# Decoder layer on one core: score products shifted for batch 1, first output projection in two tiles, down weights scaled on GpSimd, VectorE reordered

### What is the reference?

```python
x = _layernorm(x + attn0(x))               # K, V rotary, A = sum cos_sim(K) * cos_sim(V); (A * Q) @ W_out
# cross attention, 16 heads of 16, masked over 512 keys
probs = softmax(clip(where(attend, q @ k.T / 4, -10000), -50, 50))
delta = rs * ((probs @ v) @ Wo.T + bo)     # rs = clip(residual_scale, 0, 0.3)
delta = (delta - mean) / sqrt(var + 1e-5) * ln_gamma + ln_beta
x = _layernorm(x + delta)
# feed-forward
g = (x @ gate_w.T) * gate_s;  u = (x @ up_w.T) * up_s
out = ((silu(g) * u) @ down_w.T) * down_s
x = _layernorm(x + out)
```

### Which lines change?

In batch 1, a unit's first score product no longer waits for both pairs of banks; the second pair is waited for one product later. Step 15's value product moves from unit 8 to unit 7. Batch 0's output projection becomes two jobs of one token tile each, in units 9 and 10, ahead of the value products of these units, where it was one job at the end of unit 9. The norms behind it on VectorE and GpSimd go tile by tile. GpSimd scales the down weights in four products of 128 x 768, and the norm's gain by the residual scale, in its list ahead of batch 1's first inverse root; VectorE's two scalings (six instructions) are gone. ScalarE's second cast of down weights moves from step 5 to step 7 of batch 1. Half of one key-value projection of batch 1 moves ahead of the first transposes of x1.

```diff
+SCORE_PAIRS = ((0, 0), (1, 0), (0, 1))
...
-    return {1: [(("delta", 0), 7)], 6: [(("x2t", 0), 2)]}.get(w, [])
+    return {6: [(("x2t", 0), 2)]}.get(w, [])
...
 def weighed_in(u):
 
+    if u in (UNITS - 1, UNITS):
+        return [2 * u - 1, 2 * u, 2 * u + 1] if u < UNITS else [2 * u]
     return [n for n in (2 * u - 1, 2 * u) if n >= 0]
...
+        if u - UNITS - 1 in range(TT):
+            jobs += [(("delta", 0, u - UNITS - 1), [7])]
...
+            def scale_down(n):
+                pool.wait_ge(loaded["col"], 16)
+                pool.wait_ge(loaded["down"], 16)
+                pool.wait_ge(loaded["late_row"], 16)
+                run = slice(DOWN_RUN * n, DOWN_RUN * (n + 1))
+                shape = [P, DOWN_RUN, D]
+                link(nc.gpsimd.tensor_tensor(
+                    down_sb[:, run], down_sb[:, run],
+                    col[:, C_US + DOWN_RUN * n:C_US + DOWN_RUN * (n + 1)].unsqueeze(2).to_broadcast(shape), ALU.mult))
+                nc.gpsimd.tensor_tensor(down_sb[:, run], down_sb[:, run],
+                                        row[:, R_DS:R_DS + D].unsqueeze(1).to_broadcast(shape),
+                                        ALU.mult).then_inc(down_scaled, 1)
+            def scale_gain():
+                pool.wait_ge(loaded["late_row"], 16)
+                pool.wait_ge(res_ready, 2)
+                nc.gpsimd.tensor_tensor(row[:, R_LG:R_LG + D], row[:, R_LG:R_LG + D],
+                                        res2[:, 0:1].to_broadcast([P, D]), ALU.mult).then_inc(lg_ready, 1)
             def x1_shifted(b):
                 pool.wait_ge(loaded["lb"], 16 * B * TT)
                 pool.wait_ge(x1_ready[b], TT)
...
             x1_shifted(0)
             pool.wait_ge(gate_high_ready, DC)
             low(gate_hl, gate_sb[:], gate_low_ready)
+            for n in range(FC // DOWN_RUN):
+                scale_down(n)
+            scale_gain()
             inverse_root(1)
             pool.wait_ge(up_high_ready, DC)
             low(up_hl, up_sb[:], up_low_ready)
             x1_shifted(1)
-            pool.wait_ge(res_ready, 2)
...
-            def after_cross(b):
+            def inverse_root_of(b, t):
                 uses[0] += 1
                 pool.wait_ge(var_ready, uses[0])
-                link(nc.gpsimd.tensor_tensor(rstd[:, b, :], var_eps[:, b, :], power[:, 0:TT], ALU.pow))
-                ins = nc.gpsimd.tensor_tensor(rstd_rs[:, b, :], rstd[:, b, :], res2[:, 0:1].to_broadcast([P, TT]),
-                                              ALU.mult)
-                ins.then_inc(rstd_ready, 1)
-            after_cross(0)
-            inverse_root(0)
+                nc.gpsimd.tensor_tensor(rstd[:, b, t:t + 1], var_eps[:, b, t:t + 1], power[:, 0:1],
+                                        ALU.pow).then_inc(rstd_ready, 1)
+            for t in range(TT):
+                for _ in ("cross", "second"):
+                    inverse_root_of(0, t)
             pool.wait_ge(down_negated, FC // DOWN_RUN)
             low(down_hl, down_sb[:], down_low_ready)
-            after_cross(1)
+            inverse_root(1)
             inverse_root(1)
             inverse_root(0)
...
                     if b == 1 and s == 5:
                         down_negative(0)
+                    if b == 1 and s == 7:
                         down_weights(1)
...
-            def scale_down(n):
-                dve.wait_ge(loaded["down"], 16)
-                for f in range(DOWN_RUN * n, DOWN_RUN * (n + 1)):
-                    last = nc.vector.scalar_tensor_tensor(out=down_sb[:, f], in0=down_sb[:, f],
-                                                          scalar=col[:, C_US + f:C_US + f + 1],
-                                                          in1=row[:, R_DS:R_DS + D], op0=ALU.mult, op1=ALU.mult)
-                last.then_inc(down_scaled, 1)
...
+            def cross_moments(t):
+                dve.wait_ge(*filled("delta", 0, t))
+                link(nc.vector.bn_stats(stats[:, 0, t, :], ps[:, bank("delta", 0, t), D * t:D * (t + 1)]))
+                link(nc.vector.bn_aggr(mean_var[:, 0, t, :], stats[:, 0, t, :]))
+                nc.vector.tensor_scalar(var_eps[:, 0, t:t + 1], mean_var[:, 0, t, 1:2], res2[:, 1:2], EPS,
+                                        ALU.mult, ALU.add).then_inc(var_ready, 1)
+                roots[0] += 1
+                root_of_tile[t] = roots[0]
+            def cross_centre(t):
+                dve.wait_ge(lg_ready, 1)
+                nc.vector.scalar_tensor_tensor(out=delta[:, t, :], in0=ps[:, bank("delta", 0, t), D * t:D * (t + 1)],
+                                               scalar=mean_var[:, 0, t, 0:1], in1=row[:, R_LG:R_LG + D],
+                                               op0=ALU.subtract, op1=ALU.mult).then_inc(*take("delta", 0, t))
+            def cross_sum(t):
+                dve.wait_ge(*taken("delta", 0, t))
+                dve.wait_ge(rstd_ready, root_of_tile[t])
+                dve.wait_ge(x1b_ready[0], 16)
+                link(nc.vector.scalar_tensor_tensor(out=delta[:, t, :], in0=delta[:, t, :], scalar=rstd[:, 0, t:t + 1],
+                                                    in1=x1b[:, t], op0=ALU.mult, op1=ALU.add))
+            def second_moments(t):
+                link(nc.vector.bn_stats(stats[:, 0, t, :], delta[:, t, :]))
+                link(nc.vector.bn_aggr(mean_var[:, 0, t, :], stats[:, 0, t, :]))
+                nc.vector.tensor_scalar(var_eps[:, 0, t:t + 1], mean_var[:, 0, t, 1:2], 1.0, EPS,
+                                        ALU.mult, ALU.add).then_inc(var_ready, 1)
+                roots[0] += 1
+                root_of_tile[t] = roots[0]
+            def second_normalise(t):
+                dve.wait_ge(rstd_ready, root_of_tile[t])
+                nc.vector.tensor_scalar(x2[:, t, :], delta[:, t, :], mean_var[:, 0, t, 0:1], rstd[:, 0, t:t + 1],
+                                        ALU.subtract, ALU.mult).then_inc(x2_ready[0], 1)
             def delta_centre(b):
+                dve.wait_ge(lg_ready, 1)
...
                         gate_rows(1)
                     if b == 0 and s == 5:
                         take_k_low(1, 0)
-                    if b == 0 and s == 6:
-                        scale_down(0)
                     if b == 0 and s == 7:
                         stream1_sum(1)
                     if b == 0 and s == 8:
...
                         split_bo()
                         v_bias(1, 2)
                     if b == 0 and s == 15:
-                        scale_down(1)
-                    if b == 1 and s == 4:
                         split_q_high(1, 1)
                         split_q_low(1, 1)
-                    if b == 1 and s == 1:
+                    if b == 1 and s == 0:
                         turn_pv(0, 1)
-                    if b == 1 and s == 2:
                         normalise_heads(0, 1)
+                        turn_heads(0, 1)
                     if b == 1 and s == 3:
-                        turn_heads(0, 1)
+                        cross_moments(0)
+                        cross_centre(0)
                     if b == 1 and s == 5:
-                        delta_moments(0)
+                        cross_sum(0)
+                        second_moments(0)
+                        cross_moments(1)
                     if b == 1 and s == 6:
-                        delta_centre(0)
+                        cross_centre(1)
                     if b == 1 and s == 7:
-                        stream2_sum(0)
+                        cross_sum(1)
                     if b == 1 and s == 8:
-                        stream2_stats(0, 0)
-                    if b == 1 and s == 9:
-                        stream2_stats(0, 1)
-                        stream2_variance(0)
+                        second_moments(1)
                     if b == 1 and 10 <= s < 10 + TT:
-                        normalise(0, lambda t: delta[:, t, :], lambda t: x2[:, t, :], x2_ready[0], tiles=[s - 10])
+                        second_normalise(s - 10)
...
+            kv_proj(1, 1, [0])
             transposes(("x1t", 0), x1, x1_ready[0], 2)
-            kv_proj(1, 1)
+            kv_proj(1, 1, [1])
             pe.wait_ge(loaded["wq"], 16)
             q_proj(0, 0)
             feature_proj(("aq", 1), w_in_sb, z_t)
             def scores(b, w):
                 c, kt, _ = place(2 * w)
-                for half in range(2):
-                    begin("scores", b, 2 * w + half)
+                begin("scores", b, 2 * w)
                 if w % KT == 0:
                     pe.wait_ge(*taken("k", b, c))
                     pe.wait_ge(q_high_ready, DC * b + c + 1)
                 keys = slice(T * b + P * kt, T * b + P * (kt + 1))
-                for n, (u, v) in enumerate(((0, 0), (1, 0), (0, 1))):
-                    if w % KT == 0 and v == 1:
+                def product(n, half):
+                    u, v = SCORE_PAIRS[n]
+                    if w % KT == 0 and v == 1 and half == 0:
```

(63 more changed lines are left out.)

### What does the profiler show before the change?

The page is one execution under the profiler, slowest core; times in us unless marked ns, Lnnn a source line. Parts: engine busy times, 40 slices in busy tenths (PEclk is TensorE's granted clock), DMA queues, the critical chain, the costliest instruction groups (busy, mean ns, idle before and its releaser), DMA issues. The chain is left out here.

```text
span 110.7 us, 2264 instructions
## 1 busy us (share of the span) xinstructions
PE 102.3 (92%) x842; PEld 71.0 (64%) x842; DVE 87.6 (79%) x217; ACT 74.7 (67%) x112; POOL 26.1 (24%) x41
## 2 busy tenths in 40 slices
PE   6999999999999999999988998999999999999930
PEld 6846567657656665767535553533789998999820
DVE  0736995898888859889899999979979897637572
ACT  3223988968688978889879979999742352444620
POOL 7204942856252000650000003030111130200000
PEclk9999999999999999999999999999999999999997
DMA  3999999999809900089000000000077000020002
GB/s 81 280 280 334 315 418 402 302 327 232 213 7 201 178 3 6 0 157 174 6 0 0 0 6 0 0 0 6 0 145 142 6 0 0 0 95 0 6 0 95
DMA packets 8058, 12.22 MB, mean 110 GB/s; under 512 B 880, under 2 KB 5360, under 8 KB 8048
## 3 DMA queue, kind: packets, MB, share of 16 engines
q1 hardware_dynamic: 6336, 8.13, 22.4%
q0 software_dynamic: 1280, 3.80, 18.2%
q10 hardware_dynamic: 432, 0.15, 0.5%
HBM read 7.75 MB, written 0.52 MB: 75 GB/s over the span
## 5 line engine op out<-in xcount | busy, mean ns | idle before, releaser
L525 ACT ACTIVATE weights<-ps,mask_bias 128x1024 f32<-128x1024 f32 x32 | 33.9, 1112 | 6.0 <-PE ps L1155 5.4
L840 DVE TENSOR_SCALAR weights<-weights 128x1024 f32<-128x1024 f32 x32 | 21.6, 684 | 3.5 <-ACT weights L525 3.4
L1168 PE MATMUL ps<-weights,v_sb 128*32 128x256 f32 x256 | 17.8, 386 | 0.3 <-DVE weights L840 0.3
L1168 PEld LDWEIGHTS ps<-weights,v_sb 128*32 128x32 f32 x256 | 6.3, 108 | 9.8 <-DVE weights L840 3.9
L331 POOL TENSOR_TENSOR rstd<-var_eps,power 128x2 f32<-128x2 f32 x6 | 5.3, 886 | 24.1 <-DVE var_eps L603 19.5
L1155 PE MATMUL ps<-q_high,k_high 32*128 32x512 f32 x64 | 8.1, 490 | 1.5 <-ACT weights L525 0.9
L486 ACT ACTIVATE hidden_high<-silu 128x512 fp32r<-128x512 f32 x6 | 3.8, 632 | 8.3 <-DVE silu L913 6.0
L565 ACT ACTIVATE silu<-ps,col 128x256 f32<-128x256 f32 (+1 forms) x12 | 5.0, 466 | 5.8 <-PE ps L1020 5.8
L1060 PE MATMUL ps<-w_in_sb,z_t 128*128 128x512 f32 x16 | 7.9, 624 | 0.0
L1155 PEld LDWEIGHTS ps<-q_high,k_high 32*128 32x128 f32 x64 | 3.3, 181 | 7.1 <-issue 6.8
L1020 PE MATMUL ps<-x_high,gate_high 128*128 128x256 f32 x24 | 7.1, 294 | 0.2 <-issue 0.2
(11 more groups left out here) (169 smaller groups left out, 258.2 us busy)
## 6 DMA issues: line engine op xcount, KB each, us to landing
ctx_sb<-ctx_t SPq DMA_DIRECT2D x2, 512.0 KB, 7.3
w_in_sb<-w_in SPq DMA_DIRECT2D x3, 256.0 KB, 3.4
gate_sb<-gate_t SPq DMA_DIRECT2D x1, 768.0 KB, 10.7
down_sb<-down_t SPq DMA_DIRECT2D x1, 768.0 KB, 18.2
gate_low<-gate_sb POOLq DMA_DIRECT2D x1, 768.0 KB, 7.0
down_low<-down_sb POOLq DMA_DIRECT2D x1, 768.0 KB, 5.8
row<-rows SPq DMA_DIRECT2D x1, 640.0 KB, 9.3
up_sb<-up_t SPq DMA_DIRECT2D x1, 640.0 KB, 13.0
```

Of the source, the lines that this page charges most:

```text
L525: nc.scalar.activation(weights[:, (e - 1) % NE], ps[:, k0:k0 + 2, :].rearrange("p a (h s) -> p (a h) s", h=2), ACT.Exp, scale=SCORE_SCALE, ...
L840: nc.vector.tensor_scalar(w, w, E_HIGH, E_LOW, ALU.min, ALU.max).then_inc(clipped, 1)
L1168: last = nc.tensor.matmul(ps[32 * j:32 * (j + 1), bank("pv", b, c), S * half:S * (half + 1)], v_sb[:, b * KT + kt, (2 * c + half) * HG + j ...
```

### How fast was the old version?

| | |
|---|---|
| median of three runs | 112.75 us |
| the profiled execution | 112.46 us |
| its span in the profile | 110.7 us |
| TensorE matmul busy, of the span | 102.3 us, 92% |
| VectorE busy | 87.6 us, 79% |
| ScalarE busy | 74.7 us, 67% |
| GpSimd busy | 26.1 us, 24% |
| granted TensorE clock, mean | 0.994 of full speed |
| 32 exponentials, each | 1112 ns |
| 32 clips, each | 684 ns |

### What did the forecast say?

It took ScalarE to bound batch 1's attention, and TensorE batch 0's attention and the feed-forward. 112.75 - 1.3 of gains + 0.3 for GpSimd = 111.75: predicted 111.7 us, range 110.2 to 113.8.

### Faster or slower?

The edit cost 4.8% of the run time.

The changed kernel took 118.03 us (median of six runs) against 112.85 us for the kernel before: a ratio of 1.048, 95% interval 1.041 to 1.056. It is 4 to 5.5% slower; the prediction was 111.7 us. The medians are over all six executions of each kernel, the ratio is of the fast ones only: some executions are slower whatever the kernel, as one of 128.1 us of the kernel before and one of 119.64 us of the changed one. The profiled execution took 118.15 us, its span is 116.2 us.

A forecast was written before the change was run, and what follows sets the result against it.

The forecast's parts named there:

- VectorE waits for it in its fixed order ... so I charge 0.3 us: VectorE waits for GpSimd's inverse root behind the scaling products, with clips behind: a charge of 0.3 us after what buffering hides.
- The rival it gave: GpSimd's products take 3.7 us each, VectorE is held some 4 us at the root: 115.3 us; slower by over 2%: 0.16.
- The length of a product: GpSimd's products of 128 x 768 in batch 0: estimated at 2.7 us each, 10.6 us for the four.
- The gain of 1.3 us: Sum of the expected gains with small parts, before GpSimd's charge: about minus 1.3 us.
- The gap ahead of batch 1's first exponential: ScalarE's 0.69 us wait for scores; the first score product no longer waiting for the second banks takes perhaps 0.3 us off.
- The second gap should close: minus 0.6 us: ScalarE's 0.68 us gap ahead of batch 1's seventh exponential closes with the projection halved and one cast later: minus 0.6 us.
- Batch 1's attention is bound by ScalarE: its exponentials run back to back, ten in 11.11 us: In batch 1's attention ScalarE sets the time, save for two gaps of 0.69 and 0.68 us waiting for scores.
- The projection moved in the first stage may give 0.3 us: In the first stage, moving the projection forward was to gain perhaps 0.3 us.

### Why was the prediction wrong?

**The main cause.** GpSimd's four products of 128 x 768 hold VectorE while they run. Put alone into the kernel before, they took it from 112.69 to 118.11 us; taken out of the changed kernel, with no scaling anywhere, they took it from 118.03 to 112.09 us. Five VectorE instructions between 34 and 43 us took 9.02 us where they take 2.18. TensorE waited 3.94 us for a clip, and from 45 to 48 us it ran at half its clock (0.50, 1.2 GHz), so that eight matmuls took 3.64 us and not 1.99. In the stage from the exponential of step 2 to that of step 8 of batch 0, which took 17.14 us and not 11.25, that makes 4.0 us idle and 1.9 us slower matmuls. The fall of the clock was read from the traces; no run took it away alone.

The Trainium skill states the mechanism, in "SBUF — State Buffer", section "Who interferes with whom": GpSimd's only pair of SBUF ports is VectorE's second one, an exclusive lock held for a whole instruction, wanted by a VectorE `tensor_scalar` in a two-port mode and, against a GpSimd instruction that reads SBUF, by one with two SBUF inputs. The traces agree. The clip and q_high are tensor_scalar instructions on SBUF, q_low has two SBUF inputs, and both kinds stretched. That q_high ran in a two-port mode is not shown by itself; of the clip it is likely, as it takes 0.69 us for 1024 values where a tensor_tensor takes as long for 512. With each product cut in three, two instructions that read one operand from PSUM kept their 0.15 and 0.74 us amid GpSimd's work.

**The step that failed: "VectorE waits for it in its fixed order ... so I charge 0.3 us".** The prediction charged the scaling on GpSimd only as a queue, by when the inverse root behind it would come. It treated the two engines as independent while both are busy. The root came late, but because VectorE was late with its input: GpSimd sat idle for 7.43 us before it. The term was 0.3 us and measured 5.9 us. That the root's place is not the cause was tried too: with two products on GpSimd, done by 38.6 us, and the other two on VectorE, the same stage still took 1.45 us more. The rival it gave, slower by the same queue at 115.3 us, had the direction but the wrong mechanism, and too little time.

**The sign that was there.** The kernel before has two small products of GpSimd (128 x 128 elements, strided) from 25.66 us with q_high beside them. VectorE's timeline of the kernel before:

```profile
26.26 0.88 DVE L721 TENSOR_SCALAR q_high<-q_sb,col 128x256 fp32r<-128x256 f32 x2 [0.22 <-ACT q_sb L406]
...
34.74 0.61 DVE L721 TENSOR_SCALAR q_high<-q_sb,col 128x256 fp32r<-128x256 f32 x2
```

The same two instructions take 0.88 us beside GpSimd and 0.61 without it. Another pair, in the same kernel, is a product of parts of K and V, first beside two small products (from 11.00 us), then without one:

```profile
11.30 0.74 DVE L663 TENSOR_TENSOR kv_prod<-kv 128x256 f32<-128x256 f32 x1
...
27.97 0.42 DVE L663 TENSOR_TENSOR kv_prod<-kv 128x256 f32<-128x256 f32 x1
```

The 0.27 and 0.32 us are at most one small product long. With products of six times the elements, and VectorE busy for 79% of the stage, microseconds of stretch were to be expected.

**The length of a product was overestimated.** From two small products the prediction made 2.7 us each and 10.6 us together. They took 1.51 to 2.34 us, 7.85 us together, and that may hold time in which they waited for VectorE in turn. The Trainium skill has about 2.6 cycles per element at 1.2 GHz ("GPSIMD Engine Reference", section "Elementwise — side-by-side cycle accounting"), an estimate of 1.7 us for 768 elements. Two of the four lie within 0.2 us of it (1.51 and 1.81 us), the other two took 2.34 and 2.19. The error made the queue look worse than it is and didn't touch the step that failed.

**The gain of 1.3 us was about 0.3 us.** Without any scaling the changed kernel is 0.3% faster than the kernel before (interval 0.6% faster to 0.1% slower).
- The gap ahead of batch 1's first exponential shrank as forecast, from 0.69 to 0.43 us.
- "The second gap should close: minus 0.6 us" missed. Before, batch 1 had gaps of 0.15 and 0.68 us behind its first exponential; after, 0.42 us ahead of the third, and 0.77 and 0.36 us about the two tiles of the projection. ScalarE's timeline of the changed kernel:

```profile
68.86 1.12 ACT L547 ACTIVATE weights<-ps,mask_bias 128x1024 f32<-128x1024 f32 x1 [0.77 <-PE ps L1214]
72.06 1.12 ACT L547 ACTIVATE weights<-ps,mask_bias 128x1024 f32<-128x1024 f32 x1 [0.36 <-PE ps L1214]
```

  Both waits ended with a value product (L1214), where the one of 0.68 us before had ended with scores. Each tile of the projection, some 1.4 us of matmuls, stands ahead of the value products that free a buffer for ScalarE's weights. Halving the projection and putting it there moved the wait from the scores to these buffers.
- "Batch 1's attention is bound by ScalarE: its exponentials run back to back, ten in 11.11 us" was misread. Back to back, two take 2.12 us, so ten would take 10.2. The missing 0.9 us was a wait of 0.1 us per exponential, too short to be listed as idle. In five of the kernels with the shifted product eight take 8.2 us, which is back to back, and in the sixth (q split in its old place) six take 6.23; with the products alone in the kernel before, ten still take 11.12. That fits the shifted product as the source, which was not tried alone. This gain and the longer gaps nearly cancel: 19.85 us became 19.46.
- "The projection moved in the first stage may give 0.3 us" can't be judged: the exponential of step 2 began at 31.97 and 32.56 us in the two kernels without the move and at 31.32 to 32.30 us in the six with it, one execution each.
- The feed-forward takes 0.3 us more in every kernel that has the reordering; what in it does so was not found.

**What else the move of the scaling did.** It also cleared VectorE's list at step 15 of batch 0, where the new order put the split of q. With the scaling back on VectorE there, TensorE waited 1.45 us for the next clip, batch 1's attention took 20.64 us and the kernel 113.77 us; with that split of q moved back as well, it took 113.47 us, and a wait of 1.36 us stood 8 us later. So the new order depends on the move that costs the 5.9 us. With the move kept, and each product cut in three, the changed kernel took 113.91 us.

### What carries over to other kernels?

Work moved from VectorE to GpSimd isn't free while VectorE is busy with SBUF operands: charge it with VectorE's stretch, product by product, and look in the trace for one instruction whose time differs beside GpSimd and away from it. If it must move, in this kernel short instructions cost less than long ones (twelve of 128 x 256 cost 1.9 us in that stage, four of 128 x 768 cost 5.9). When a group of instructions looks back to back, compare its pitch with that of the shortest pair before calling the engine the limit.

### What did the runs show of the hardware?

- Four GpSimd products cost four times as much as two in the stage of batch 0 (5.9 and 1.45 us): some 2.4 us of VectorE's delay were hidden by TensorE's lag behind the clips, and with four the clock fell too, which made 1.9 us.
- The granted clock fell to 0.50 behind waits of TensorE of 3.94 and of 2.72 us, and stayed at 1.00, until TensorE had nothing left to do, in kernels whose longest wait for a clip was 1.45 us. It fell not at the wait but behind it, with TensorE busy again: by an estimate from the windows' clocks (0.77 from 44 to 45 us, 0.60 from 41 to 42 us), 0.8 and 1.9 us after the wait had ended.
- A string of GpSimd pieces doesn't always let VectorE in: one clip waited 1.83 us, as long as two products of 128 x 256, while each q_high and q_low gave up 0.4 us.
